# Mixer of a vision tower on one core: two of the four out-projection tiles are computed in two halves over channels

**Trace summary.** The page is one execution under the profiler, slowest core; times in us unless marked ns, Lnnn a source line. Parts: engine busy times, 40 slices in busy tenths (PEclk is TensorE's granted clock), DMA queues, the critical chain, the costliest instruction groups (busy, mean ns, idle before and its releaser), DMA issues. The chain is left out here.

```text
span 3321.7 us, 66112 instructions
## 1 busy us (share of the span) xinstructions
PE 2889.5 (87%) x24456; PEld 2396.6 (72%) x24456; DVE 2032.5 (61%) x3288; ACT 1344.6 (40%) x2468; POOL 1086.6 (33%) x1280
## 2 busy tenths in 40 slices
PE   0674658999999999999999999669999999999999
PEld 0673546777777777777777777537888888888888
DVE  7784669788877888778887888353332233222332
ACT  1113525555555555555555555352322222222321
POOL 3551204455444554455444555401000000000000
PEclk9999879999999999999999999889999999999999
DMA  2038622333333333333333333250000000000000
GB/s 59 0 51 211 210 71 97 102 118 89 110 96 102 102 107 100 97 111 99 100 104 99 106 101 101 58 172 14 14 14 14 27 14 14 14 16 25 14 14 14
DMA packets 132928, 247.71 MB, mean 75 GB/s; under 512 B 16000, under 2 KB 83200, under 8 KB 132352
## 3 DMA queue, kind: packets, MB, share of 16 engines
q1 hardware_dynamic: 130304, 234.78, 24.5%
q10 hardware_dynamic: 2304, 8.42, 0.7%
HBM read 195.96 MB, written 47.19 MB: 73 GB/s over the span
## 5 line engine op out<-in xcount | busy, mean ns | idle before, releaser
L968 PE MATMUL m_pi<-m_xn,w_hi 128*128 128x257 f16 x4608 | 818.9, 282 | 24.2 <-DMA m_xn<-scratch_xn 16.3
L968 PE MATMUL m_pi<-m_xn,w_lo 128*128 128x257 f16 x2304 | 645.6, 280 | 0.0
L968 PEld LDWEIGHTS m_pi<-m_xn,w_hi 128*128 128x128 f16 x4608 | 441.5, 100 | 133.0 <-issue 39.5
L1265 DVE SCALAR_TENSOR_TENSOR m_acc<-m_xb,m_cw,m_acc 128x257 f32<-128x257 f32 x960 | 466.9, 554 | 88.3 <-ACT m_acc L1107 88.3
L1283 DVE TENSOR_TENSOR_SCAN m_dec<-m_dec,m_ident 128x386 f32<-128x386 f32 x512 | 460.0, 939 | 0.0
L1705 ACT ACTIVATE f_sg<-f_pg,ws_ug 128x257 f32<-128x257 f32 x256 | 122.2, 477 | 749.3 <-PE f_pg L1620 749.1
L1757 DVE SCALAR_TENSOR_TENSOR f_mid<-f_pu,ws_ug,f_sg 128x257 f32<-128x257 f32 x256 | 124.2, 485 | 461.1 <-PE f_pu L1620 461.1
L1620 PE MATMUL f_pg<-f_x,ug_hi 128*128 128x257 f16 x2048 | 359.5, 276 | 16.7 <-issue 9.8
L1620 PE MATMUL f_pu<-f_x,ug_hi 128*128 128x257 f16 x2048 | 358.4, 275 | 12.4 <-issue 12.4
L968 PE MATMUL m_pi<-m_yn_hi,o_hi 128*128 128x257 f16 x1024 | 283.1, 276 | 18.2 <-POOL m_yn_lo L1393 18.2
L1389 POOL TENSOR_TENSOR m_sq<-m_sq 128x257 f32<-128x257 f32 x128 | 84.4, 659 | 615.2 <-ACT m_sq L1168 615.2
(11 more groups left out here) (230 smaller groups left out, 5367.0 us busy)
## 6 DMA issues: line engine op xcount, KB each, us to landing
m_dec<-scratch_a SPq DMA_DIRECT2D x128, 772.0 KB, 4.3
p_wst<-in_W_in SPq DMA_DIRECT2D x16, 576.0 KB, 5.6
m_rs<-scratch_rs SPq DMA_DIRECT2D x64, 129.0 KB, 3.4
p_hb<-scratch_h SPq DMA_DIRECT2D x16, 514.0 KB, 6.4
scratch_xn<-p_xsp ACTq DMA_DIRECT2D x16, 514.0 KB, 5.9
m_xn<-scratch_xn SPq DMA_DIRECT2D x16, 514.0 KB, 5.9
m_hb<-scratch_h SPq DMA_DIRECT2D x64, 128.5 KB, 4.0
scratch_h<-m_h SPq DMA_DIRECT2D x64, 128.5 KB, 4.0
```

The costliest lines, as they stand in the source:

```text
L968: ins = nc.tensor.matmul(dst, w(k), x(k), start=k == 0 and m == 0, stop=k == k_tiles - 1 and m == 2)
L1265: STT(out=acc[:, slot, j, :], in0=xb[:, slot, j, k:k + L], scalar=cw[:, c + j, k:k + 1], in1=acc[:, slot, j, :], op0=ALU.mult, op1=ALU.add ...
```

**Timings so far.**

| what | value |
|---|---|
| time, median of 3 runs | 3322.14 us |
| profiled execution: time, span | 3323.56 us, 3321.7 us |
| PE (TensorE) busy | 2889.5 us, 87% of the span |
| DVE (VectorE) busy | 2032.5 us, 61% |
| ACT (ScalarE) busy | 1344.6 us, 40% |
| POOL (GpSimd) busy | 1086.6 us, 33% |
| mixer, from 1395 to 1500.2 us: PE, DVE busy in these 105.2 us | 97.75 us, 86.12 us |
| from the first small matmul of one batch (869.7 us) to that of the 11th after it (2024.5 us) | 1154.8 us, so 105.0 us a batch |

**Task.**

```python
y = y.reshape(B, L, D_SSM) * silu(z)                 # D_SSM = 2048
yg = y.reshape(B, L, 8, 256)                         # 8 groups of channels
y = (yg * rsqrt(mean(yg * yg, axis=-1, keepdims=True) + EPS)).reshape(B, L, D_SSM) * norm_w
return y @ W_out + b_out                             # 2048 -> 512 channels
...
h = h + mixer(layernorm(h))
```

**Change tried.** Output tiles 0 and 1 are each computed as two sums over eight channel blocks. The first halves are made in units 1 and 2, the second halves in units 3 and 4. Tiles 2 and 3 stay whole, in units 5 and 6. A first half is read as a whole tile was: ScalarE adds the bias and writes h1, GpSimd adds h. A second half is read by ScalarE into the buffer that held h, and GpSimd adds it to h1. So there are two more PSUM tiles in a batch, with one more ScalarE pass and one more GpSimd pass each. The number of tile numbers in a batch must be a multiple of 3, so it goes from 45 to 48: the norm tile of unit 7 now counts as three tiles where it counted as two, and the tile behind it takes the bank of the norm tile itself.

```diff
-    STEP = 45
+    STEP = 48
-    LATER = (0, 4, 9, 13, 19, 24, 30, 35)
+    LATER = (0, 4, 10, 15, 21, 26, 32, 37)
+    OUT = {1: (0, (0,)), 2: (1, (0,)), 3: (0, (1,)), 4: (1, (1,)), 5: (2, (0, 1)), 6: (3, (0, 1))}
...
     def tiles(g):
-        return 2 if g == GROUPS - 1 else 1
+        return 3 if g == GROUPS - 1 else 1
...
     def out_tile(b, g):
-        return g - 3 if 3 <= g <= 6 and not (static(b) and b == 0) else None
+        return Mamba.OUT.get(g) if not (static(b) and b == 0) else None
+    def added(b, j, half):
+        return 6 * b + (j + 1 if j < 2 and half == 0 else j + 3)
...
-            def out_project(tile, q, b, j):
-                pe.wait_ge(lo_done, 8 * b + 8)
-                pe.wait_ge(hi_done, 8 * b + 8)
+            def out_project(tile, q, b, j, halves):
+                pe.wait_ge(lo_done, 8 * b + 4 + 4 * halves[-1])
+                pe.wait_ge(hi_done, 8 * b + 4 + 4 * halves[-1])
                 pe.wait_ge(tile_free, tile - PB + 1)
                 cols = slice(j * P, j * P + P)
-                split_mm(pi[q][:, 0:L], ZT, ...
+                split_mm(pi[q][:, 0:L], GROUPS * halves[0], GROUPS * halves[-1] + GROUPS, ...
...
                         if not last(b):
                             pe.wait_ge(xn_in, 16 * (b + 2))
-                            project_bc(tile + 2, q + 2, 0)
+                            project_bc(tile + 3, q + 3, 0)
                         heads(u, g % 2)
...
+            def second_half(tile, q, b, j):
+                act.wait_ge(h1_done, Mamba.added(b, j, 0))
+                act.wait_ge(tile_full, tile + 1)
+                A(hb[:, j % 2, :], pi[q % PB][:, 0:L], ACT.Identity,
+                  scale=1.0 / (X_SCALE * O_SCALE)).then_inc(tile_free, 1)
...
-            def add_residual(b, j, tile):
+            def add_residual(b, j, tile, half=1):
                 pool.wait_ge(tile_free, tile + 1)
-                pool.wait_ge(h_in[j % 2], 16 * (2 * b + j // 2 + 1))
+                if j < 2 and half == 1:
+                    pool.wait_ge(h1_done, Mamba.added(b, j, 0))
+                else:
+                    pool.wait_ge(h_in[j % 2], 16 * (2 * b + j // 2 + 1))
                 TT(h1[:, j % 2, :], h1[:, j % 2, :], hb[:, j % 2, :], ALU.add).then_inc(h1_done, 1)
```

More of the change, by code:

```diff
@@ L724, in base @@
             return Mamba.FIRST[g]
-        return 3 + Mamba.STEP * b + Mamba.LATER[g]
+        return 1 + Mamba.STEP * b + Mamba.LATER[g]
     @staticmethod
@@ L733, in x @@
     def x(b, g):
-        return 6 if g == GROUPS - 1 else 0
+        return 7 if g == GROUPS - 1 else 0
     @staticmethod
     def z(b, g):
-        return 8 if g == GROUPS - 1 else 3 if Mamba.sums(b, g) else 2
+        return 9 if g == GROUPS - 1 else 3 if Mamba.sums(b, g) else 2
     @staticmethod
@@ L763, in out_tile @@
     def out_tile(b, g):
-        return g - 3 if 3 <= g <= 6 and not (static(b) and b == 0) else None
+        return Mamba.OUT.get(g) if not (static(b) and b == 0) else None
+    @staticmethod
+    def added(b, j, half):
+        return 6 * b + (j + 1 if j < 2 and half == 0 else j + 3)
     @staticmethod
@@ L866, in _, with load_h, store_h1 @@
             decays(1, 0, 1, 1)
-            def load_h(b, j):
-                if not (static(b) and b == 0 and j < 2):
-                    sp.wait_ge(h1_done, 4 * b + j - 1)
+            def load_h(b, j, at=1):
+                if j >= 2:
+                    sp.wait_ge(h1_done, Mamba.added(b, j - 2, at))
+                elif not (static(b) and b == 0):
+                    sp.wait_ge(h1_done, Mamba.added(b - 1, j + 2, 1))
                 sp.dma_start(hb[:, j % 2, :], scratch["h"][b][:, j, :]).then_inc(h_in[j % 2], 16)
-            def store_h1(b, j):
-                sp.wait_ge(h1_done, 4 * b + j + 1)
+            def store_h1(b, j, at=None):
+                sp.wait_ge(h1_done, Mamba.added(b, j, 1) if at is None else at)
                 sp.dma_start(scratch["h1"][b][:, j, :], h1[:, j % 2, :]).then_inc(h1_out[j % 2], 16)
@@ L953, in _ @@
             for j in range(KT):
-                store_h1(NB - 1, j)
+                store_h1(NB - 1, j, 6 * (NB - 1) + j + 1)
                 if j < 2:
-                    load_h(NB - 1, j + 2)
+                    load_h(NB - 1, j + 2, 0)
             for j in range(2):
@@ L963, in _, with split_mm @@
         def _(pe):
-            def split_mm(dst, k_tiles, w_hi, w_lo, x_hi, x_lo):
-                for k in range(k_tiles):
+            def split_mm(dst, first, stop, w_hi, w_lo, x_hi, x_lo):
+                for k in range(first, stop):
                     for m, (w, x) in enumerate(((w_hi, x_hi), (w_hi, x_lo), (w_lo, x_hi))):
-                        ins = nc.tensor.matmul(dst, w(k), x(k), start=k == 0 and m == 0,
-                                               stop=k == k_tiles - 1 and m == 2)
+                        ins = nc.tensor.matmul(dst, w(k), x(k), start=k == first and m == 0,
+                                               stop=k == stop - 1 and m == 2)
                 ins.then_inc(tile_full, 1)
@@ L976, in project @@
                 cols = slice(cols * P, cols * P + P)
-                split_mm(pi[q][:, 0:L], KT, lambda k: keep["w_hi"][:, k, cols], lambda k: keep["w_lo"][:, k, cols],
+                split_mm(pi[q][:, 0:L], 0, KT, lambda k: keep["w_hi"][:, k, cols], lambda k: keep["w_lo"][:, k, cols],
                          lambda k: xn[:, 0, k, :], lambda k: xn[:, 1, k, :])
@@ L1014, in norm @@
                 ins.then_inc(tile_full, count)
-            def out_project(tile, q, b, j):
-                pe.wait_ge(lo_done, 8 * b + 8)
-                pe.wait_ge(hi_done, 8 * b + 8)
+            def out_project(tile, q, b, j, halves):
+                pe.wait_ge(lo_done, 8 * b + 4 + 4 * halves[-1])
+                pe.wait_ge(hi_done, 8 * b + 4 + 4 * halves[-1])
                 pe.wait_ge(tile_free, tile - PB + 1)
                 cols = slice(j * P, j * P + P)
-                split_mm(pi[q][:, 0:L], ZT, lambda k: keep["o_hi"][:, k, cols],
+                split_mm(pi[q][:, 0:L], GROUPS * halves[0], GROUPS * halves[-1] + GROUPS, lambda k: keep["o_hi"][:, k, cols],
                          lambda k: keep["o_lo"][:, k, cols], lambda k: yn_hi[:, k, :], lambda k: yn_lo[:, k, :])
@@ L1075, in batch @@
                             pe.wait_ge(xn_in, 16 * (b + 2))
-                            project_bc(tile + 2, q + 2, 0)
+                            project_bc(tile + 3, q + 3, 0)
                         heads(u, g % 2)
                         if not last(b):
-                            project_bc(tile + 2, q + 2, 1)
+                            project_bc(tile + 3, q + 3, 1)
                             project_x(tile + x, q + x, 0)
@@ L1087, in batch @@
                         if Mamba.out_tile(b, g) is not None:
-                            out_project(tile + Mamba.out(b, g), (q + Mamba.out(b, g)) % PB, b - 1, Mamba.out_tile(b, g))
+                            out_project(tile + Mamba.out(b, g), (q + Mamba.out(b, g)) % PB, b - 1, *Mamba.out_tile(b, g))
             batches(pe, batch)
-            end = Mamba.base(NB - 1, 7) + 2
+            end = Mamba.base(NB - 1, 7) + 3
             norm(end, end % PB, UNITS // 2 - 1, 1)
             for j in range(KT):
-                out_project(end + 1 + j, (end + 1 + j) % PB, NB - 1, j)
+                out_project(end + 1 + j, (end + 1 + j) % PB, NB - 1, j, (0, 1))
         @block.scalar
@@ L1202, in batch @@
                         if not last(b):
-                            pair_bc(tile + 2, q + 2, b + 1, 0)
+                            pair_bc(tile + 3, q + 3, b + 1, 0)
                         square(u - 1, (g - 1) % 8, pair_norm)
                         if not last(b):
-                            pair_bc(tile + 2, q + 2, b + 1, 1)
+                            pair_bc(tile + 3, q + 3, b + 1, 1)
                             silu_c(b + 1)
@@ L1220, in batch @@
                         if out_tile is not None:
-                            residual(tile + Mamba.out(b, g), q + Mamba.out(b, g), b - 1, out_tile)
+                            (residual if out_tile[1][0] == 0 else second_half)(
+                                tile + Mamba.out(b, g), q + Mamba.out(b, g), b - 1, out_tile[0])
                     if split is not None:
@@ L1347, in batch @@
                         p = 10 * b + 10
-                        convolve(p, 0, ZT + 2, tile + 2)
-                        convolve(p + 1, 1, ZT, tile + 4)
+                        convolve(p, 0, ZT + 2, tile + 3)
+                        convolve(p + 1, 1, ZT, tile + 5)
                         convolve(p + 2, 0, 0, tile + Mamba.x(b, g))
@@ L1360, in _ @@
             batches(dve, batch)
-            invert(UNITS // 2 - 1, Mamba.base(NB - 1, 7) + 2)
+            invert(UNITS // 2 - 1, Mamba.base(NB - 1, 7) + 3)
         @block.gpsimd
@@ L1434, in batch @@
                     if out_tile is not None:
-                        add_residual(b - 1, out_tile, Mamba.base(b, g) + Mamba.out(b, g))
```

(5 more changed lines are left out.)

**Outcome.** Faster: a run takes 0.58% less time than it did.

The changed kernel takes 3303.0 us (median of 4 runs, 3299.54 to 3306.32) against 3322.18 us before: a ratio of 0.9942, with a 95% interval of 0.9928 to 0.9957, or 19 us less. Its profiled execution has a span of 3304.5 us.

The account below looks back on a forecast made before the run. The mixer was taken to alternate between units bound by DVE and units bound by PE. Filled idle time -34, unit 7's stall +20 and friction +3 made -11 us, so 3311 us, with a range of 3299 to 3325.

Parts of the forecast that it names:

- -34 for the filled idle time: Units 1 to 4: out-tile halves of about 2.67 us fill PE's idle time, gaining 2.3 us a batch, 34 over 15.
- +20 for the stall: Unit 7: first tile of B and C waits for the norm tile's bank; 1.33 us passed on, 15 times, 20 us.
- +3 for friction: Whole kernel: 3 us added for friction between nearly balanced engines; the extra ScalarE and GpSimd passes lie in idle time.
- TensorE has idle time in units 1 and 2 and none in unit 3: Mixer: PE works 8.90 us while DVE works all 10.70 in unit 1; PE works 14.06 of 14.10 in unit 3.
- Units 3 and 4 come down to about 11.4 us: Units 3 and 4: each loses 2.67 us, to about 11.4 us, still a little over what DVE needs.
- The rival named in the prediction: DVE holds shortened units 3 and 4: 1 us a batch gained, GpSimd's gates add 0.4, about 3333 us; slower 0.14.

**Why the time fell by 19 us, and why the prediction held.**

**The cause.** Out-projection work of TensorE was moved from units where TensorE set the time into units where VectorE did, and TensorE did it there in time it had idle. The four units concerned went from 48.42 to 44.85 us a batch, and the moved work is nearly free in its new place: with seven of the eight channel blocks of each first half left out, 70 us of TensorE work, the kernel was 8.5 us faster and no more. With the moved halves and no stall in unit 7 the kernel ran 42 us below the one before (3272.32 against 3314.11; by the interval 38 to 49). The changed kernel keeps only 19 of that, since its tile numbering makes TensorE wait in unit 7 for ScalarE's table load and read of the norm tile; that stall put alone into the kernel before cost 29 us (3343.08, by the interval 23 to 34), and taking it out of the changed kernel gave 24, with about 7 either way.

The Trainium skill says, in Perfetto Trace Analysis, section Optimization Strategy, that where the most-contended engine changes over time "performance may be improved by interleaving those regimes". The trace agrees: the regimes were units of one batch, and evening them out gave 3.57 us in 48.42.

**Step by step.** The prediction was 3311 us, as -34 for the filled idle time, +20 for the stall and +3 for friction. The measured 3303.0 lies in its range of 3299 to 3325, and the direction was right.

- *TensorE has idle time in units 1 and 2 and none in unit 3.* Right: unit 1 had 8.90 us of TensorE in 10.70, and unit 3 had 14.06 in 14.10.
- *The halves gain 2.3 us a batch, 34 in all.* Right in kind and too small. In the traces units 1 and 2 grew by 1.85 us, where 5.33 less 2.3 makes 3.0, and the four units gained 3.57 us a batch, 51 us over the profiled mixer. In the kernel without the stall unit 0 gave 9.8 us of it back, and 42 us were left of the whole change. Half a microsecond of the miss is plain idle time. In a batch at full clock TensorE stood idle for 1.8 us in unit 1 (8.90 busy in 10.70) and 1.0 in unit 2 (8.61 in 9.60), 2.8 us together and not 2.3. Another 0.34 us a batch (a mean of 9.94 for unit 2 against 9.60 at full clock), does not show as a wait at all. In the kernel before, four of seven batches had no wait at the end of unit 2, yet the unit took 10.2 us and not 9.6. The granted clock was lower in such a unit. Busy times of two units 2 of the kernel before:

```profile
1207.67:1217.88 10.21, 10.20 (x73) 7.60 (x73) 9.71 (x18) 5.15 (x11) 4.49 (x6) 0.83 0.38 103
1418.44:1428.04 9.60, 8.61 (x72) 6.76 (x73) 9.60 (x18) 5.14 (x11) 4.51 (x6) 1.00 0.43 121
```

  TensorE is busy 10.20 us in the first and 8.61 in the second with the same work. A mean of 0.83 is part of the unit at 2.4 GHz and part at 1.2. In the changed kernel, where TensorE works through units 1 and 2, unit 2 took 11.10 or 11.11 us in all seven batches. So some slack hid in slow matmuls. The remaining 0.4 us of the miss was not followed up. The clock did not rise on the whole: its mean over the mixer is 0.97 before and after.
- *Units 3 and 4 come down to about 11.4 us, still held by TensorE.* Right, 11.34 and 10.99; by the prediction's own numbers unit 4 comes to 11.0. That VectorE needs less was not to be read from unit 3 of the kernel before, where it was busy for 12.55 us. What bears it out is the sum: in one batch each, VectorE's work in units 1 to 4 was 43.6 us of 48.7 before and 43.5 of 44.85 after, only spread otherwise over the units. The rival named in the prediction, that VectorE holds units 3 and 4, is nearly true all the same. VectorE worked 10.28 and 10.66 us in them, and with seven eighths of the first halves left out unit 4 took 11.74 us with VectorE busy in all of it. There was about 0.8 us a batch between the changed kernel and that run, 44.85 against 44.05 us for the four units.
- *The first tile of B and C, now in the bank of unit 7's norm tile, is no longer hidden behind the read of that tile: 1.33 us, passed on to the next batch, 20 in all.* The mechanism is right, with a wait of 1.92 us where 1.9 was foreseen. The size was somewhat too small in unit 7 itself, which grew by 1.9 us a batch, 29 in the profiled mixer. For the whole kernel it is less clear: 24 us by taking it out and 29 by putting it in, and only the second, by its interval of 23 to 34, is clear of 20. In six of seven batches unit 7 grew by 1.2 to 1.8 us; in the seventh the granted clock fell to 0.91 in it, and it took 19.95 us. Over all fifteen units 7 of the changed kernel's trace the clock fell in five, which took 19.2 to 20.9 us, and in the kernel before in one. The fall of the clock was not in the sum. The Trainium skill, in Perfetto Trace Analysis, section Optimization Strategy, says that the same gap repeated "can mean there isn't enough SBUF/PSUM for the next tile". The trace agrees: the gap came in every batch, and went back to 0.48 us when that tile had its own bank, with three banks as before.
- *The extra ScalarE and GpSimd passes lie in idle time; 3 us for friction.* Nearly. VectorE's busy time rose by 15.7 us over the kernel (2032.5 to 2048.2) though its work is the same; in unit 2 the added GpSimd pass goes with about 0.45 us a batch of it, as its times in the last section show. TensorE, which has no wait left at the end of that unit, is the later engine there. No run shows the 3 us by themselves.

That -11 came within 8 us of the measured -19 is in part luck. In the profiled mixer the four units gave 51 us where 34 was foreseen, and unit 7 took 29 where 20 was. In whole kernels the halves without the stall gave 42, where -34 and +3 make 31, and the stall took the 24 that are the difference to the changed kernel. Both sizes were too small, and their errors partly cancelled.

What stays open is in which share the clock and the plain delay make up the 1.6 to 1.9 us of the stall: no run held the clock. Why unit 0 grew in the kernel without the stall is open too.

**What to carry to other kernels.**

Look for units of a loop in which different engines set the time, and move independent work of the one from where it is late to where it waits; count the idle time of all its waits there, and look at the granted clock beside them, as here 0.34 us a batch more lay in units where the matmuls were slow and nothing waited. When tiles go round a few banks by number, a change in their count moves which tile shares a bank with a slow reader: place the spare number where the reader is long done. Moving it from unit 7 to unit 5 was worth about as much as the whole change, 24 us against 19.

**What was not expected of the hardware.**

One more GpSimd pass goes with a slower VectorE. In unit 2 GpSimd's added pass of 0.73 us comes ahead of its gating. The gating was over 0.3 us before VectorE's convolution began (1424.56 and 1424.88 us), and now overlaps it. First the gating of the kernel before, then the added pass and the gating of the changed one:

```profile
1423.27 1.29 POOL L1377 TENSOR_TENSOR m_yg<-m_yg,m_zs 128x514 f32<-128x514 f32 x1
```

```profile
1412.28 0.73 POOL L1418 TENSOR_TENSOR m_h<-m_h,m_hb 128x257 f32<-128x257 f32 x1
...
1413.50 1.28 POOL L1393 TENSOR_TENSOR m_yg<-m_yg,m_zs 128x514 f32<-128x514 f32 x1
```

The convolution's six instructions in unit 2 (durations of one in ns: shortest, median, longest), first in the kernel before and then in the changed one:

```profile
L1265 DVE SCALAR_TENSOR_TENSOR m_acc<-m_xb,m_cw,m_acc x6: 453/472/474, 1424.9 to 1426.8; 128x257 f32<-128x257 f32 x6
```

```profile
L1281 DVE SCALAR_TENSOR_TENSOR m_acc<-m_xb,m_cw,m_acc x6: 472/474/927, 1414.1 to 1416.6; 128x257 f32<-128x257 f32 x6
```

Five are as before and the first took 927 ns. It began at 1414.13 us, while GpSimd gated from 1413.50 to 1414.78. That the two collide is read from these times. It goes with the pass from kernel to kernel: over twelve batches of each trace the six instructions of unit 2 took, by their summed durations, 2.83 and 2.86 us in the two kernels without a first half, and 3.10 to 3.31 in all that have one. In fifteen batches that is about 7 us of the 15.7 by which VectorE's busy time rose; the rest was not followed up. The Trainium skill, in GPSIMD Engine Reference, section Specifications, says that GpSimd's interfaces to SBUF are shared with VectorE, with contention where a VectorE instruction has two SBUF inputs. These instructions read m_xb and m_acc, two such inputs, and the trace agrees.

The part behind the mixer, mostly the feed-forward stage, which the change does not touch, was not quite the same: from the mixer's last matmul to the end it took 1153.7 us before and 1157.9 after. The busy times of 900 us of it, before and after, at nearly the same distance from the end:

```profile
2411.00:3311.00 900.00, 877.78 (x7796) 764.27 (x7795) 254.29 (x519) 230.03 (x488) 72.65 (x61) 0.99 0.05 16
```

```profile
2394.00:3294.00 900.00, 877.18 (x7759) 762.57 (x7757) 251.97 (x515) 229.01 (x486) 72.20 (x61) 0.98 0.05 16
```

The same PE busy time holds 37 matmuls fewer, at a granted clock of 0.98 and not 0.99. Another execution of the same changed kernel took 1154.9 us for this stretch, and the kernel before with only the stall added 1151.0. So a few microseconds of a whole kernel's time can lie in a stage that was not changed, and differences of that size are not to be read as work of the change. What moves them is not shown.
